# Graph layer on one NeuronCore: slot signals by threes, and rows of x and xn rebuilt on chip

## The chip, the cores and the metric

The kernel runs on one core of one Trainium2 chip. The core has five engines that run their own instruction streams and meet only at semaphores: TensorE (PE in the profile, its weight loads PEld), VectorE (DVE), ScalarE (ACT), GpSimd (POOL) and SyncE (SP), the last one used here only to issue transfers. The metric is device microseconds for one execution; lower is better.

## The reference

x has 12500 rows of 256 floats, and the graph 212500 edges, sorted by destination. What is computed:

```python
xn = _layernorm(x)
x  = x + gnn(xn, edge_weight, src, dst) + mix(xn)
x  = x + ffn(_layernorm(x))

# gnn
agg     = segment_sum(edge_val[:, None] * xn[edge_src], edge_dst, N)
support = (1.0 + eps) * xn + agg
gnn     = relu(support @ W1.T + b1) @ W2.T + b2

# mix: logmap0(proj(xn)) = s * xn for each row; then a 256 -> 768 projection with batch norm,
# relu, a linear attention over groups of 32 channels, a 512 -> 256 projection, tanh-like maps

# ffn: the 6249 rows with the largest routing weight x3 @ wr pass a gelu MLP
# (256 -> 1024 -> 256), are scaled by their weight and added to their row; x3 = _layernorm(x)
```

(In the kernel the rows that the last stage picks fill 25 groups of 256, and x3 of the text is the layer-normalized row, x2 the row before.) For each row, mix needs s·xn with the channels on the partitions, gnn needs xn itself, and the sum needs x.

## The kernel before

**Stages.** A first stage (14 groups of 7 tiles of 128 rows) normalizes x, writes xn to the DRAM tensor `xn_dram` and keeps s·xn, transposed, in the on-chip tensor `resident` (there called h0T). Then come the batch-norm statistics, from 201 us the **main loop**, from 3060 us the choice of rows (routing), and from 3164 us the **FFN** stage. The main loop has 49 passes of 2 tiles (h = 0, 1). A pass does mix and aggregation for its own two tiles, and a software-pipelined tail (GNN layers, sum, layernorm, store) for the two tiles of the pass before.

**Aggregation.** A tile has 18 slots of 128 edges, a pass 36. For a slot POOL gathers 128 rows of xn_dram by an indirect DMA (L759) into `msg[q]`, q = slot mod 18 (`RING`); DVE makes a weighted one-hot matrix `sel[q]` (L918); PE multiplies them (L1091, "an edge") and adds up in PSUM. Three semaphores tie the ring together: PE's edge waits for `sel_ready` and `msg_landed[q]`, and signals `slot_used`, once per edge; DVE signals `sel_ready` once per one-hot; POOL waits for `slot_used` ahead of each gather, DVE ahead of each one-hot. So POOL can be at most 18 slots ahead of PE.

**Order.** On PE and DVE the other work of the pass is put between edges and one-hots by two tables written by hand: `PE_AT` and `DVE_AT` give the number of the slot at which a step is put in. DVE's one-hots run 8 slots (`LEAD`) ahead of PE's edges. PE's steps: h1 (L1121, the 256 to 768 projection, three parts, `h1_done`), qkv (L1130, L1131, two halves, `s2_done`), outT (L1141), ft (L1155, one for each half, `ft_done`), supT (L1163, transposes of support), w1 (L1174), w2 (L1181). ACT reads what these leave in PSUM: L776 the squares of qkv, L847 the relu of h1, L832 supT, L839 the relu of w1. DVE reads ft at L956, w2 at L983; L977 is `take_sup` (support = (1+eps)·xn + agg), L983 to L991 `combine`, L1003 to L1006 `tail_out`.

**Loads and stores of a pass.** SP loads, for each half, 128 rows of xn (L681, for `take_sup`) and of x (L685, for `combine`), two windows of edges (L696), and stores, for each half, `pair` = (x2 + x3, x3) to `pair_dram` (L689) and x2 + x3 to `out` (L691): 10 transfers.

**FFN.** For a group POOL gathers 2 x 128 rows of 2 KB from pair_dram (L1431), PE transposes x3 (L1559) and runs the two MLP layers (L1570, L1580), DVE weighs x3 (L1510) and forms the rows, and POOL scatters them to `out` (L1445). POOL gathers two groups ahead.

## Time and profile before

| | us |
|---|---|
| median of 3 runs (lowest, highest) | 3571.83 (3571.59, 3572.38) |
| the profiled execution, its own time | 3570.14 |
| its span | 3568.5 |
| busy: PE | 2737.7 (77%) |
| busy: DVE | 1814.6 (51%) |
| busy: ACT | 1338.2 (38%) |
| busy: POOL | 1829.6 (51%) |

The profiled execution is 1.6 us over its span and 1.7 us under the median. A pass of the main loop in its middle takes 57.9 us (ACT's L776 of the first half starts at 1502.85 and again at 1560.75). No engine is busy through: the profile has to be read for waits. In a timeline row, the bracket is the engine's idle time ahead of the row and what ended it; "remote" means a signal that the profile puts to no instruction, "issue" that nothing was waited for that it shows. In rows with "xN", N instructions in succession are put together, "start us, us" is the start of the first and the time to the end of the last.

### The profile page before, as it was taken

Reading aid. Unit: us, or ns where it says so; the run is one execution under the profiler, and the core shown is the slowest. Engines: PE = TensorE matmul, PEld = TensorE weight load, DVE = VectorE, ACT = ScalarE, POOL = GpSimd, SP = SyncE. Lnnn points to the kernel's source line nnn. Section 1 sums busy time; section 2 is a strip of 40 time slices with the busy share of each in tenths; the row PEclk is TensorE's granted clock in tenths of the full one; section 3 lists DMA queues with packets and bytes.
Section 4 is the critical chain, followed back from the end, with each engine's and each line's share of the span. In section 5 each row is a group of like instructions: output and inputs, shape, how many; then the busy total and the mean of one; then the engine's idle time right before and its main releaser. Section 6 shows DMA issues by size and latency. Waiting matters only on the chain.

```text
span 3568.5 us, 41900 instructions
## 1 busy us (share of the span) xinstructions
PE 2737.7 (77%) x11618; PEld 2221.6 (62%) x11618; DVE 1814.6 (51%) x6217; ACT 1338.2 (38%) x3456; POOL 1829.6 (51%) x1958
## 2 busy tenths in 40 slices
PE   6767777777777878777777777787877777399997
PEld 5555666666665656566666666565656665288886
DVE  6635555555554646555655555464645555631111
ACT  4623443434343434344343434343434444012222
POOL 0046656565656566565656565656656565012222
PEclk9878878788888878787878888888878788669999
DMA  6423333333433333333334333433333333101111
GB/s 196 145 68 103 111 98 115 96 116 94 117 95 116 100 111 103 105 110 97 114 97 116 94 117 94 115 100 111 104 103 112 97 112 99 52 29 47 50 53 40
DMA packets 192822, 352.64 MB, mean 99 GB/s; under 512 B 52836, under 2 KB 118010, under 8 KB 192516
## 3 DMA queue, kind: packets, MB, share of 16 engines
q0 software_dynamic: 91568, 253.11, 25.2%
q1 hardware_dynamic: 95974, 92.52, 8.0%
q10 hardware_dynamic: 5072, 4.57, 0.4%
q8 instruction: 90, 1.47, 0.2%
q14 instruction: 118, 0.97, 0.1%
HBM read 292.30 MB, written 57.75 MB: 98 GB/s over the span
## 4 chain that ended last, share of the span: by engine, by line
PE 28%; another core or an unknown queue 23%; ACT 19%; DVE 15%; issue 11%; DMA 2%; POOL 1%; ACTq 0%; DVEq 0%; POOLq 0%
PE bank L1181 5%; PE qkv L1580 5%; DVE sel L918 4%; PE qkv L1131 4%; ACT work L778 3%; PE bank L1091 3%; PE bank L1183 3%; ACT work L847 3%; ACT work L776 2%; DMA resident<-pair_dram,resident 2%; PE qkv L1130 2%; ACT work L801 1%; PE bank L1378 1%; ACT work L808 1%
## 5 line engine op out<-in xcount | busy, mean ns | idle before, releaser
L759 POOL DMA_INDIRECT msg<-xn_dram,window x1764 | 1719.9, 975 | 1221.3 <-PE bank L1091 547.2
L1091 PE MATMUL bank<-msg,sel 128*128 128x256 f32 x3528 | 957.0, 400 | 167.3 <-issue 164.0
L1091 PEld LDWEIGHTS bank<-msg,sel 128*128 128x128 f32 x3528 | 671.3, 200 | 326.2 <-issue 248.4
L918 DVE TENSOR_SCALAR sel<-iota,window_dst,window 128x128 f32<-128x128 f32 x1764 | 520.8, 354 | 8.0 <-PE bank L1213 0.7
L334 DVE TENSOR_TENSOR work<-work 128x2 f32<-128x2 f32 (+2 forms) x309 | 49.1, 159 | 694.0 <-ACT work L784 424.2
L847 ACT ACTIVATE work<-bank,cols 128x256 f32<-128x256 f32 x294 | 144.2, 558 | 631.1 <-remote 613.0
L1131 PE MATMUL qkv<-mixW,work 128*128 128x128 f32 x1176 | 355.8, 405 | 0.0
L1131 PEld LDWEIGHTS qkv<-mixW,work 128*128 128x128 f32 x1176 | 312.5, 325 | 9.2 <-issue 9.2
L776 ACT ACTIVATE work<-qkv 128x768 bf16<-128x768 f32 x98 | 79.5, 811 | 634.5 <-PE qkv L1131 324.2
L1181 PE MATMUL bank<-w2T,work 128*128 128x256 f32 x392 | 199.5, 663 | 153.1 <-ACT work L839 128.4
L1155 PE MATMUL bank<-wresT,work 128*128 128x256 f32 x784 | 201.4, 401 | 146.2 <-issue 131.6
L1121 PE MATMUL bank<-resident,wqkvT 128*128 128x256 f32 x1176 | 280.6, 382 | 1.1 <-issue 1.1
L1155 PEld LDWEIGHTS bank<-wresT,work 128*128 128x128 f32 x784 | 144.9, 195 | 201.8 <-issue 169.3
L1130 PE MATMUL qkv<-ident,work 128*128 128x128 f32 x588 | 242.6, 413 | 21.8 <-ACT work L797 21.5
L1181 PEld LDWEIGHTS bank<-w2T,work 128*128 128x128 f32 x392 | 113.3, 319 | 224.9 <-ACT work L839 148.1
L1121 PEld LDWEIGHTS bank<-resident,wqkvT 128*128 128x128 f32 x1176 | 225.3, 192 | 32.6 <-issue 1.5
L1431 POOL DMA_INDIRECT resident<-pair_dram,resident x50 | 48.4, 968 | 357.4 <-DVE resident L1504 339.8
L956 DVE SCALAR_TENSOR_TENSOR work<-bank,work,bres_row 128x256 f32<-128x256 f32 x98 | 47.0, 479 | 298.2 <-remote 287.2
L1163 PE MATMUL bank<-ident,work 128*128 128x128 f32 x196 | 57.9, 354 | 176.3 <-issue 91.1
L1484 ACT ACTIVATE resident<-bank,resident 128x256 f32<-128x256 f32 x200 | 84.0, 471 | 260.5 <-PE bank L1570 259.6
L1570 PE MATMUL bank<-resident 128*128 128x256 f32 x800 | 179.4, 383 | 0.7 <-ACT resident L1476 0.7
L1580 PE MATMUL qkv<-resident 128*128 128x256 f32 x800 | 176.8, 379 | 0.0
(260 smaller groups left out, 4017.9 us busy)
## 6 DMA issues: line engine op xcount, KB each, us to landing
msg<-xn_dram,window POOLq DMA_INDIRECT x1764
pair_dram<-work SPq DMA_DIRECT2D x98, 256.0 KB
xn_dram<-work SPq DMA_DIRECT2D x14, 896.0 KB, 7.7
work<-xn_dram SPq DMA_DIRECT2D x98, 128.0 KB
work<-in_x SPq DMA_DIRECT2D x97, 128.0 KB
out<-work SPq DMA_DIRECT2D x97, 128.0 KB
work<-in_x SPq DMA_DIRECT2D x13, 896.0 KB, 5.9
window<-in_edges SPq DMA_DIRECT2D x98, 27.0 KB
```

What stands on the lines that cost most here:

```text
L759: nc.gpsimd.indirect_dma_start(out=msg[q][:, :], out_offset=None, in_=xn_dram[:, :], in_offset=bass.IndirectOffsetOnAxis(ap=window[t % WIN ...
L776: s.activation(sq_t, qkv[:, :, :, 0, :].rearrange("p r i c -> p (r i) c"), ACT.Square, accum_out=nsq[h][:, 0:1])
L847: ins = s.activation(h2T[:, k], banks[H1_BANK[q]][:, e * D:(e + 1) * D], ACT.Relu, scale=bn_a[:, k:k + 1], bias=bn_b[:, k:k + 1])
L918: v.tensor_scalar(sel[k % RING][:, :], iota[:, :], window_dst[b][:, k % SLOTS:k % SLOTS + 1], window[b][:, k % SLOTS, 2:3].bitcast(F32), A ...
L1091: te.matmul(agg[h][:, 0:D], sel[q][:, :], msg[q][:, :], start=(k % SLOTS == 0), stop=False, skip_group_check=True).then_inc(slot_used, 1)
L1121: ins = te.matmul(banks[H1_BANK[q]][:, e * D:(e + 1) * D], wqkvT[:, c, k * P:(k + 1) * P], h0T[:, c, bass.ds(i * (2 * P), 2 * P)], start=( ...
L1130: te.transpose(qkv[:, k // 2, k % 2, 0, :], lhs, ident[:, :])
L1131: ins = te.matmul(qkv[:, k // 2, k % 2, 1, :], lhs, mixW[:, k, :], start=True, stop=True)
L1155: ins = te.matmul(banks[FT_BANK[h]][:, 0:D], outT[:, c], wresT[:, c], start=(c == 0), stop=(c == 3))
L1181: te.matmul(banks[W2_BANK[h]][:, 0:D], gT[:, c, h * P:(h + 1) * P], w2T[:, c], start=(c == 0), stop=False)
L1570: ins = te.matmul(hid_banks[q][:, e * D:(e + 1) * D], fw1[:, c, k * P:(k + 1) * P], xT[f][:, c], start=(c == 0), stop=(c == C - 1))
L1580: ins = te.matmul(y_bank[:, j * D:(j + 1) * D], hT[:, k, j * P:(j + 1) * P], fw2[:, k], start=(k == 0), stop=(k == HC - 1))
```

## The change

Three things.

1. **By threes** (`TRIO = 3`). PE signals `slot_used` only with each third edge, DVE `sel_ready` only with each third one-hot, and PE, DVE, POOL and SP wait once per three slots, for the whole three.
2. **Rows on chip.** PE transposes the pass's s·xn back (`turn_row`, two 128x128 transposes for each half, ahead of supT, into the free half of its bank), and ACT scales it by 1/s into `xn_row` (`take_row`, behind L832). The loads of xn and x are gone: x is xn·std + mean, with `node_std`, `node_mean` and `node_inv` kept for each row by three small copies in each of the 14 groups of the first stage. `combine` forms xn·std + w2 (mean is added in `tail_out`).
3. **Only the result is stored.** One store of x2 + x3 for both halves of a pass; pair_dram is gone. After the main loop four small DVE operations make `token` (two floats for each row, a mean and a factor), which is stored once. The FFN stage gathers 1 KB rows of `out` and 8-byte rows of `token_dram`, 4 indirect DMAs for a group where there were 2, and DVE rebuilds x3 (two 128x256 operations) before PE transposes it.

```diff
+TRIO = 3
...
         def norm_vector(dve, stats_turn):
             def step(g, h, landed, before):
...
+                v.tensor_copy(node_mean[:, bass.ds(g * G, G)], mv[:, :, 0])
...
                 link(v.tensor_tensor(t[:, 1], var[:, 0], y[:, 0], ALU.mult))
+                v.tensor_copy(node_std[:, bass.ds(g * G, G)], t[:, 1])
...
                 v.scalar_tensor_tensor(s0, ln, 0.5, s0, ALU.mult, ALU.mult).then_inc(s0_ready, 1)
+                dve.wait_ge(s0_ready, g + 1)
+                v.tensor_copy(node_inv[:, bass.ds(g * G, G)], s0)
...
         def bn_vector(dve):
...
+            v.tensor_scalar(node_inv[:, :], node_inv[:, :], 1e-30, None, ALU.max)
...
+            v.reciprocal(node_inv[:, :], node_inv[:, :])
...
         def main_sync(sp):
-            def load_xn(i, h):
...
-            def load_x(j, h, n=P):
...
-            def store(j, h, n=P):
-                sp.wait_ge(out_ready, j * 2 + (h + 1))
-                sp.dma_start(row_range(pair_dram, j * (2 * P) + h * P, P), pair[h].rearrange("p a d -> p (a d)")
-                             ).then_inc(pair_stored[h], 16)
-                sp.dma_start(row_range(out, j * (2 * P) + h * P, n), pair[h][:n, 0]).then_inc(base_stored[h], 16)
+            def store(j):
+                sp.wait_ge(out_ready, 2 * j + 2)
+                if j < NS - 1:
+                    sp.dma_start(out[2 * j * P:2 * (j + 1) * P].rearrange("(t p) d -> p t d", p=P), base
+                                 ).then_inc(base_stored, 16)
...
+            sp.wait_ge(token_ready, 1)
+            sp.dma_start(token_dram.rearrange("(t p) k -> p t k", p=P), token[:, :, :]).then_inc(token_stored, 16)
...
         def main_pool(pool):
...
-                    pool.wait_ge(slot_used, t * SLOTS + k + 1)
+                    if k % TRIO == 0:
+                        pool.wait_ge(slot_used, (t * SLOTS + k) // TRIO + 1)
...
         def main_scalar(act):
...
+            def take_row(i, h, turned):
+                s.activation(xn_row[i % 2][h], turned, ACT.Copy, scale=node_inv[:, 2 * i + h:2 * i + h + 1]
+                             ).then_inc(row_ready, 1)
...
             def tail_supT(j, h):
...
+                if j + 1 < NS:
+                    take_row(j + 1, h, banks[SUP_BANK[h]][:, D:2 * D])
...
         def main_vector(dve, stats_turn):
...
             def edge(i, k):
-                dve.wait_ge(slot_used, i * STEP_SLOTS + k + 1)
+                if k % TRIO == 0:
+                    dve.wait_ge(slot_used, (i * STEP_SLOTS + k) // TRIO + 1)
...
-                                ).then_inc(sel_ready, 1)
+                if k % TRIO == TRIO - 1:
+                    ins.then_inc(sel_ready, 1)
...
             def take_sup(i, h):
...
-                dve.wait_ge(xnin_landed[h], i * 16 + 16)
+                dve.wait_ge(row_ready, i * 2 + (h + 1))
...
             def combine(j, h, link):
...
-                dve.wait_ge(xin_landed[h], j * 16 + 16)
-                v.tensor_tensor(u_row, xin[h], banks[W2_BANK[h]][:, 0:D], ALU.add).then_inc(w2_read, 1)
+                v.scalar_tensor_tensor(u_row, xn_row[j % 2][h], node_std[:, t:t + 1], banks[W2_BANK[h]][:, 0:D],
+                                       ALU.mult, ALU.add).then_inc(w2_read, 1)
...
             def tail_out(j, h, link):
...
-                link(v.tensor_tensor(pair[h][:, 0], x2b[h], pair[h][:, 1], ALU.add))
+                link(v.scalar_tensor_tensor(base[:, h], x2b[h], node_mean[:, t:t + 1], x3[:, h], ALU.add, ALU.add))
...
         def main_tensor(pe):
             def edge(i, k):
...
-                pe.wait_ge(sel_ready, i * STEP_SLOTS + (k + 1))
+                if k % TRIO == 0:
+                    pe.wait_ge(sel_ready, (i * STEP_SLOTS + k) // TRIO + 1)
...
-                          skip_group_check=True).then_inc(slot_used, 1)
+                if k % TRIO == TRIO - 1:
+                    ins.then_inc(slot_used, 1)
...
+            def turn_row(i, h, to):
+                t = 2 * i + h
+                for c in range(C):
+                    ins = te.transpose(to[:, c * P:(c + 1) * P], h0T[:, c, t * P:(t + 1) * P], ident[:, :])
+                return ins
...
             def tail_supT(j, h):
...
+                if j + 1 < NS:
+                    turn_row(j + 1, h, banks[SUP_BANK[h]][:, D:2 * D])
...
         def ffn_pool(pool):
             def gather(g, f):
...
-                        out=pairs[f][j].rearrange("p a d -> p (a d)"), out_offset=None, in_=pair_dram[:, :],
+                        out=pairs[f][j][:, 0], out_offset=None, in_=out[:, :],
+                        in_offset=bass.IndirectOffsetOnAxis(ap=gather_id[f][:, j:j + 1], axis=0)
+                    ).then_inc(pair_landed[f], 16)
+                    nc.gpsimd.indirect_dma_start(
+                        out=sel_mk[f][:, j], out_offset=None, in_=token_dram[:, :],
...
             def weigh(g, f):
...
+                for j in range(2):
+                    ins = v.tensor_scalar(pairs[f][j][:, 1], pairs[f][j][:, 0], sel_mk[f][:, j, 0:1], sel_mk[f][:, j, 1:2],
+                                          ALU.subtract, ALU.mult)
+                ins.then_inc(normed, 1)
...
             def turn(g, f):
-                pe.wait_ge(pair_landed[f], g * 16 + (32 - 16 * f))
+                pe.wait_ge(normed, g + 1)
```

How the order of instructions moves, at three places. In these listings [waits ...] names the semaphores that an instruction waits for.

PE around the second ft of a pass (edges are L1091), before:

```order
L1091 MATMUL bank<-msg,sel 128x256 [waits msg_landed6,sel_ready]
L1091 MATMUL bank<-msg,sel 128x256 [waits msg_landed7,sel_ready]
L1091 MATMUL bank<-msg,sel 128x256 [waits msg_landed8,sel_ready]
L1141 MATMUL bank<-ident,work 128x128 [waits ft_read,om_ready]
L1141 MATMUL bank<-ident,work 128x128 x3
L1091 MATMUL bank<-msg,sel 128x256 [waits msg_landed9,sel_ready]
L1091 MATMUL bank<-msg,sel 128x256 [waits msg_landed10,sel_ready]
L1155 MATMUL bank<-wresT,work 128x256 [waits h2_ready,outT_ready]
L1155 MATMUL bank<-wresT,work 128x256 x3
L1091 MATMUL bank<-msg,sel 128x256 [waits msg_landed11,sel_ready]
```

and after (edges are L1105 there, ft is L1171):

```order
L1105 MATMUL bank<-msg,sel 128x256 [waits msg_landed6,sel_ready]
L1105 MATMUL bank<-msg,sel 128x256 [waits msg_landed7]
L1105 MATMUL bank<-msg,sel 128x256 [waits msg_landed8]
L1157 MATMUL bank<-ident,work 128x128 [waits ft_read,om_ready]
L1157 MATMUL bank<-ident,work 128x128 x3
L1105 MATMUL bank<-msg,sel 128x256 [waits msg_landed9,sel_ready]
L1105 MATMUL bank<-msg,sel 128x256 [waits msg_landed10]
L1171 MATMUL bank<-wresT,work 128x256 [waits h2_ready,outT_ready]
L1171 MATMUL bank<-wresT,work 128x256 x3
L1105 MATMUL bank<-msg,sel 128x256 [waits msg_landed11]
```

The instructions keep their places; only the edges of slots 0, 3, 6, ... mod 18 wait for one-hots, and only those of 2, 5, 8, ... signal, so the three that hold q = 9, 10, 11 are signalled behind ft, with q = 11.

PE around supT at the end of a pass, before:

```order
L1091 MATMUL bank<-msg,sel 128x256 [waits msg_landed0,sel_ready,sup_ready]
L1163 MATMUL bank<-ident,work 128x128 [waits outT_ready,sup_ready]
L1163 MATMUL bank<-ident,work 128x128
L1091 MATMUL bank<-msg,sel 128x256 [waits msg_landed1,sel_ready]
L1163 MATMUL bank<-ident,work 128x128 [waits ft_read,sup_ready]
L1163 MATMUL bank<-ident,work 128x128
L1130 MATMUL qkv<-ident,work 128x128 [waits v_read,h2_ready]
```

and after (the transposes of `resident` at L1178 are turn_row):

```order
L1105 MATMUL bank<-msg,sel 128x256 [waits msg_landed0,sel_ready,sup_ready]
L1178 MATMUL bank<-ident,resident 128x128 [waits outT_ready,sup_ready]
L1178 MATMUL bank<-ident,resident 128x128
L1187 MATMUL bank<-ident,work 128x128 x2
L1105 MATMUL bank<-msg,sel 128x256 [waits msg_landed1]
L1178 MATMUL bank<-ident,resident 128x128 [waits ft_read,sup_ready]
L1178 MATMUL bank<-ident,resident 128x128
L1187 MATMUL bank<-ident,work 128x128 x2
L1146 MATMUL qkv<-ident,work 128x128 [waits v_read,h2_ready]
```

Four transposes more stand between the last edges and the first half's qkv (L1130, after: L1146).

POOL in a group of the FFN stage, before:

```order
L231 ISA [waits y_ready]
L231 REGISTER_ALU [waits ids_staged]
L1431 DMA resident<-pair_dram,resident 128x512 x2
L1445 DMA out<-resident 12500x256 x2
L231 ISA [waits y_ready]
```

and after:

```order
L239 ISA [waits y_ready]
L239 REGISTER_ALU [waits ids_staged]
L1463 DMA resident<-out,resident 128x256
L1467 DMA resident<-token_dram,resident 128x2
L1463 DMA resident<-out,resident 128x256
L1467 DMA resident<-token_dram,resident 128x2
L1481 DMA out<-resident 12500x256 x2
L239 ISA [waits y_ready]
```

Two gathers of 8-byte rows stand between and behind the two large ones, ahead of the scatters.

## Rows read from the trace of the kernel before

**Rows 1.** Waits, whole span; engine, line, ended by: us in all, times, longest.

```profile
ACT work L847 <- remote: 613.0, 49, 16.1
...
ACT work L776 <- remote: 310.3, 48, 18.3
```

**Rows 2.** Timeline of one pass, PE; start, length, line, operation, [idle before].

```profile
1506.53 2.07 PE L1181 MATMUL bank<-w2T,work 128*128 128x256 f32 x4 [2.80 <-ACT work L839]
...
1518.43 2.75 PE L1091 MATMUL bank<-msg,sel 128*128 128x256 f32 x12
...
1524.20 1.89 PE L1121 MATMUL bank<-resident,wqkvT 128*128 128x256 f32 x8
...
1535.63 1.99 PE L1155 MATMUL bank<-wresT,work 128*128 128x256 f32 x8 [1.54 <-issue]
...
1549.63 0.69 PE L1163 MATMUL bank<-ident,work 128*128 128x128 f32 x2 [1.70 <-DVE work L977]
...
1553.53 0.63 PE L1131 MATMUL qkv<-mixW,work 128*128 128x128 f32 x2
```

**Rows 3.** Timeline of the same pass, ACT.

```profile
1502.85 0.81 ACT L776 ACTIVATE work<-qkv 128x768 bf16<-128x768 f32 x1 [5.39 <-remote]
...
1548.33 1.02 ACT L847 ACTIVATE work<-bank,cols 128x256 f32<-128x256 f32 x2 [12.76 <-remote]
...
1560.75 0.81 ACT L776 ACTIVATE work<-qkv 128x768 bf16<-128x768 f32 x1 [6.80 <-remote]
```

**Rows 4.** Timeline of the same pass, POOL.

```profile
1525.98 1.28 POOL L759 DMA_INDIRECT msg<-xn_dram,window  x1 [0.30 <-issue]
1528.74 0.94 POOL L759 DMA_INDIRECT msg<-xn_dram,window  x1 [1.48 <-PE bank L1091]
...
1544.28 0.94 POOL L759 DMA_INDIRECT msg<-xn_dram,window  x1 [0.30 <-issue]
1547.68 0.95 POOL L759 DMA_INDIRECT msg<-xn_dram,window  x1 [2.45 <-remote]
...
1557.82 0.95 POOL L759 DMA_INDIRECT msg<-xn_dram,window  x1 [0.30 <-issue]
```

**Rows 5.** Timeline of the same pass, DVE: one-hots (L918) and the read of ft.

```profile
1530.31 0.95 DVE L918 TENSOR_SCALAR sel<-iota,window_dst,window 128x128 f32<-128x128 f32 x3
...
1536.49 1.88 DVE L918 TENSOR_SCALAR sel<-iota,window_dst,window 128x128 f32<-128x128 f32 x7
...
1547.40 0.48 DVE L956 SCALAR_TENSOR_TENSOR work<-bank,work,bres_row 128x256 f32<-128x256 f32 x1 [6.49 <-remote]
```

**Rows 6.** Timeline of the first pass, ACT.

```profile
262.29 1.02 ACT L847 ACTIVATE work<-bank,cols 128x256 f32<-128x256 f32 x2 [4.55 <-remote]
```

**Rows 7.** Timeline of 250 to 275 us, SP.

```profile
265.99 0.33 SPq L681 DMA_DIRECT2D work<-xn_dram  x1
```

**Rows 8.** Groups of instructions with their forms: busy us, mean ns of one.

```profile
L985 DVE SCALAR_TENSOR_TENSOR work<-work 128x256 f32<-128x256 f32 x98 | 47.5, 485 | 3.5
...
L983 DVE TENSOR_TENSOR work<-work,bank 128x256 f32<-128x256 f32 x98 | 40.5, 413 | 4.7 <-PE bank L1183 4.5
...
L408 DVE TENSOR_SCALAR work<-work 128x7 f32<-128x7 f32 x14 | 2.4, 172 | 0.5
```

**Rows 9.** Timeline of an FFN group, POOL.

```profile
3314.66 0.96 POOL L1431 DMA_INDIRECT resident<-pair_dram,resident  x1 [0.31 <-issue]
```

**Rows 10.** Timeline of the same group, DVE.

```profile
3318.24 0.43 DVE L1510 CUSTOM_DVE_ANT_0 resident<-resident,wr_row 128x256 f32<-128x256 f32 x1 [5.69 <-DMA resident<-pair_dram,resident]
```

**Rows 11.** Timeline of the same group, PE.

```profile
3318.26 0.66 PE L1559 MATMUL bank<-ident,resident 128*128 128x128 f32 x4 [0.88 <-DMA resident<-pair_dram,resident]
...
3333.60 0.66 PE L1559 MATMUL bank<-ident,resident 128*128 128x128 f32 x4 [0.88 <-DMA resident<-pair_dram,resident]
```

**Rows 12.** Windows: us, busy of PE, PEld, DVE, ACT, POOL, granted clock, DMA.

```profile
1504.00:1516.00 12.00, 9.47 (x25) 6.22 (x26) 7.74 (x21) 6.58 (x13) 5.77 (x7) 0.50 0.22 66
```

**Rows 13.** Timeline of the end of routing, POOL.

```profile
3164.47 0.95 POOL L1431 DMA_INDIRECT resident<-pair_dram,resident  x1 [98.13 <-DVE resident L1504]
```

109 lines of the change are left out of this document (58 added, 51 removed).

## The prediction, made blind

> **What bounds the kernel now.** I read the list of waits first, then one pass of the main loop engine by engine, since 49 passes of 57.9 us make up four fifths of the time. The list [rows 1] puts 613 us of ACT's idle time ahead of L847 and 310 us ahead of L776 to "remote", with 49 and 48 cases, once a pass each. A signal whose sender is not shown is suspicious, so I looked for who should have sent it. In the timeline of PE the second ft of the pass ends at 1535.63 + 1.99 = 1537.62 [rows 2]; its reader, DVE's L956, starts at 1547.40 [rows 5], 9.8 us later, and ACT's L847 at 1548.33 [rows 3], though h1 was done long before. The first qkv ends at 1553.53 + 0.63 = 1554.16 [rows 2]; its reader, ACT's L776, starts at 1560.75 [rows 3], 6.6 us later. So PE has done the work and the reader doesn't learn of it. That is 16.4 us of a pass.
>
> What ends these holds stands in POOL's timeline [rows 4]. Gathers follow each other every 1.25 us (0.95 and a gap of 0.30). POOL's unbroken run ends at 1544.28 + 0.94 = 1545.22, and DVE reads 2.2 us after; the next run ends at 1557.82 + 0.95 = 1558.77, and ACT reads 2.0 us after. An earlier, shorter hold has the same form: run ended at 1525.98 + 1.28 = 1527.26, and the next gather, waiting for a PE signal, at 1528.74. My reading: while POOL issues gather upon gather, PE's signals get out late, and they get out 1.5 to 2.2 us after POOL stops for want of slots. POOL stops when it is 18 slots ahead of the last edge whose signal it has seen. The critical path of a pass thus runs through POOL's credits, and it is these that the change alters. Transfers of SP are not the cause: in the first pass ACT's L847 starts at 262.29 behind 4.55 us of "remote" [rows 6], and SP's first load comes only at 265.99 [rows 7].
>
> **Part 1, signals by threes.** The run that ends at 1545.22 contains the gather that the signal of edge 28 released: 28 + 18 = 46. With the change the edges 27 and 28 belong to an incomplete three (27 to 29; edge 29 stands behind ft), so POOL may go only to slot 26 + 18 = 44. It stops two gathers earlier, 2 x 1.25 = 2.5 us, and the hold with it. Against that, the restart after the earlier hold needs a whole three: up to 0.5 us later. So 2.0 us at least; if the three 24 to 26 is caught by the hold too, three gathers more, 2.5 + 3 x 1.25 - 0.5 = 5.8 us. The run before the second hold has the same number of free slots as before, so I give it nothing. In the row the signals before slot 27 are in time, so I stay near the lower end: 3.0 us a pass. 47 passes have this form: **-141 us** (from -94 to -273).
>
> What waits longer: an edge whose number is 0 mod 3 now waits for the one-hot two further. Slot 21 needs one-hot 23, the first of the three at 1530.31, and slot 27 needs one-hot 29, the first of the row at 1536.49 [rows 5], ready at 1536.84. Then come edges 27 and 28 (0.43) and ft starts at 1537.3 in place of 1535.63: 1.7 us late. It ends at 1539.3, and its reader gets the signal at about 1544.4 (1547.40 less 3.0) by the hold. So this costs nothing as long as the hold covers it; without cover it costs 47 x 1.7 = 80 us, which is in the rivals. Behind PE's waiting edge are queued ft, six edges and h1, whose readers are all in the same hold.
>
> The signals that PE no longer gives cost PE nothing: twelve edges in a row, each with a signal, take 2.75 us, eight h1 matmuls with one signal take 1.89 us [rows 2], which is a pitch of 0.215 us for both ((2.75 - 0.38) / 11 and (1.89 - 0.38) / 7). The Trainium skill (TensorE: Matmul & The Clock Gate, "The cost: per-tile semaphore tail") says that increments serialize at 26.3 ns each; 24 fewer in a pass would give an estimate of 0.63 us, 30 us in all, and the sum would be 30 us lower. The trace does not agree: 0.215 us either way.
>
> **Part 2, rows on chip.** Four transposes a pass: the two of a supT take 0.69 us [rows 2], so 1.4 us of PE in a pass. They stand ahead of the first qkv, which ends 6.6 us before it is read, so the second hold covers them (price without cover: 47 x 1.4 = 66 us). take_row on ACT is like half of L847's pair, at most 0.51 us [rows 3], and stands behind L832 in the same cover. On DVE `combine` changes from the form of L983 to that of L985, 413 to 485 ns [rows 8], tail_out likewise; 0.07 us a pass can reach the path: +3 us. The loads of xn and x go, which nobody waited for in that pass: 0. In the first stage three copies of 0.17 us (L408) [rows 8] a group lie on DVE's chain; two can stand beside ACT's work: 14 x 0.25 = +3.5 us. The operations for `token`, reciprocal and maximum: +1.6 us.
>
> **Part 3, one store, and the FFN.** The stores of pair had no waiter: 0. In the FFN stage a group has two more indirect DMAs. One takes 0.96 + 0.31 = 1.27 us of POOL [rows 9], and the last of them is now what DVE waits for: +2.5 us. Its landing is shorter, since before 256 KB landed 2.6 us after POOL had finished (3315.62 to 3318.24 [rows 9, 10]) and now 1 KB; no row shows so small a gather, so I bound it by no shortening and by half, 0 to -1.3 us, and take -0.9. DVE's two operations ahead of PE's transposes are each like L983 to L985: +0.9 us. Together **+2.5 us** (2.1 to 3.4). Is that on the path? PE's period is 15.34 us [rows 11], and it idles only 0.88 us, ahead of L1559, for that very landing. Yes, in full: 23 groups x 2.5 = **+58 us**. The first group has it too, +3.4 (no landing saved).
>
> **Sum.** Against the profiled execution: 3570.14 - 141 + 58 + 3.4 + 3.5 + 3 + 1.6 = 3498.6; the median lies 1.7 us higher: **3500 us**. The costs apart from the loop's gain are +70 us. The case's own range, from the bounds: 3360 to 3555.
>
> **The rivals.**
>
> **A, slower: the loop gains nothing.** POOL's stop is not what ends the holds but goes with it, or the later ft takes back what the earlier stop gives. Then only the costs stay: 3571.8 + 70 = 3642. It decides from the point where the gain of a pass is under 70 / 47 = 1.5 us. For it: it takes only 1.5 us of disagreement in a hold of 9.8; the 1.7 us of the one-hots are nearly that. Against it: three holds in one pass end at 1.5 to 2.2 us after a stop.
>
> **B, slower too: TensorE's clock falls in every FFN group.** In the main loop PE stood idle for 2.80 us ahead of 1506.53 [rows 2], and the granted clock from 1504 to 1516 was 0.50 [rows 12], the lower of its two levels (1.2 against 2.4 GHz). PE's idle time in a group goes from 0.88 to about 3.4 us. If the clock falls there and comes back some 10 us later, about 10 us of matmuls take twice as long: +5 us a group, 23 x 5 = +115: 3615.
>
> **C, faster: the lateness shrinks with the number of signals or transfers.** I cannot say why signals are late. If they stand in a queue whose length counts, a third of them leaves a third of the second hold too: 6.6 x 2/3 = 4.4 us, 47 x 4.4 = 207: 3293. The first pass [rows 6, 7], late with hardly a transfer, speaks against the transfers, not against the signals.
>
> **D, much faster: the lateness goes altogether.** Then POOL is the bound, 36 x 1.25 = 45 us and some 2 us to start again, 47 for 57.9: 3571.8 - 47 x 10.9 + 70 = 3130. Nothing in the rows calls for it.
>
> **E: the small rows are slow to store.** POOL stands idle 98.13 us before the first gather of the FFN [rows 13], which covers the store of 12544 rows of 8 bytes if that takes less; beyond it each microsecond is added. I put that at 3590 and above. The Trainium skill (DMA: Bandwidth & Descriptors, "Specifications") names 512 B as the least transfer for line rate and a read-modify-write below it; no row shows a transfer of 8 bytes. By that rule the sum would still be 3500 unless 100 KB took 98 us.
>
> **How the numbers follow.** Forecast 0.48, A 0.20, B 0.10, C 0.13, D 0.06, E 0.03. The range of 8 in 10 reaches to C below and to A above, 3285 to 3650, and leaves out D and the tails. A measurement tells 0.2%, 7 us, from no change. Faster by more: the forecast's case but for 0.03 of it, C and D, 0.62; the same 0.05; slower (A, B, E and the forecast's upper tail) 0.33.
>
> **What would show it.** Right: a pass of about 54.9 us; POOL's run before the hold of ft two gathers shorter, the reader of ft still 2 us behind POOL's last gather; ACT's L776 still 6 us behind qkv; an FFN period of 17.8 us with a clock of 1.00. Wrong: readers that start right behind PE (C, D), a pass of 57 us or more (A), a clock under 1.00 in the FFN windows (B), an idle time over 98 us of POOL with the token store as its end (E).

## The result, and the profile after

| | us |
|---|---|
| the changed kernel, median of 10 runs (lowest, highest) | 3586.8 (3578.3, 3604.8) |
| the kernel before, median of 10 runs (lowest, highest) | 3571.0 (3567.1, 3575.1) |
| ratio | 1.0051, 95% interval 1.0034 to 1.0068 |
| profiled executions, spans | 3568.5 before, 3590.9 after |

The change made the kernel 0.5% slower, where 3500 us and 2% faster were forecast. The 22.4 us between the two spans divide as follows, by first and last rows of the stages: up to the first norms of the main loop (ACT's L776, after: L777) +1.3; from there to the last norms of the loop 2796.4 before, 2738.4 after, **-58.0**; from there to the first weighing of the FFN stage +5.6; the 24 periods of FFN groups 363.3 before, 442.6 after, **+79.3**; the end -5.8. Passes now take 55.2 to 60.8 us, before 55.9 to 58.2. So the loop gained, but 1.2 us a pass and not 3.0, and the FFN stage lost more than forecast.

One pass of the changed kernel, which begins with ACT's L777 at 1539.67. PE (ft is L1171, supT L1187, turn_row L1178, qkv L1147, an edge L1105; beside [rows 2]):

```profile
1566.82 0.70 PE L1105 MATMUL bank<-msg,sel 128*128 128x256 f32 x2 [2.29 <-DVE sel L929]
...
1574.30 1.89 PE L1171 MATMUL bank<-wresT,work 128*128 128x256 f32 x8
...
1584.21 0.44 PE L1178 MATMUL bank<-ident,resident 128*128 128x128 f32 x2 [1.74 <-DVE work L989]
...
1586.47 0.39 PE L1147 MATMUL qkv<-mixW,work 128*128 128x128 f32 x2
```

DVE, the read of the second ft, beside [rows 5]:

```profile
1581.96 0.48 DVE L968 SCALAR_TENSOR_TENSOR work<-bank,work,bres_row 128x256 f32<-128x256 f32 x1 [4.54 <-remote]
```

ACT, beside [rows 3] (L854 reads h1, L837 supT; L831 is take_row):

```profile
1539.67 0.81 ACT L777 ACTIVATE work<-qkv 128x768 bf16<-128x768 f32 x1 [6.32 <-remote]
...
1582.28 1.02 ACT L854 ACTIVATE work<-bank,cols 128x256 f32<-128x256 f32 x2 [9.80 <-remote]
...
1586.63 0.38 ACT L837 ACTIVATE work<-bank 128x256 f32<-128x256 f32 x1 [2.38 <-remote]
1586.91 0.47 ACT L831 ACTIVATE work<-bank,node_inv 128x256 f32<-128x256 f32 x1
1589.51 0.38 ACT L837 ACTIVATE work<-bank 128x256 f32<-128x256 f32 x1 [2.13 <-remote]
...
1595.34 0.81 ACT L777 ACTIVATE work<-qkv 128x768 bf16<-128x768 f32 x1 [4.99 <-remote]
```

POOL, beside [rows 4]:

```profile
1578.93 0.95 POOL L760 DMA_INDIRECT msg<-xn_dram,window  x1 [0.30 <-issue]
1582.25 0.94 POOL L760 DMA_INDIRECT msg<-xn_dram,window  x1 [2.38 <-PE bank L1105]
...
1592.26 0.95 POOL L760 DMA_INDIRECT msg<-xn_dram,window  x1 [0.30 <-issue]
1596.14 0.94 POOL L760 DMA_INDIRECT msg<-xn_dram,window  x1 [2.94 <-remote]
```

In this pass the form is the one that the prediction read out of the kernel before. ft ends at 1574.30 + 1.89 = 1576.19, is read at 1581.96, and POOL's run ended at 1579.88: a hold of 5.8 us instead of 9.8, released 2.1 us after POOL's last gather. qkv ends at 1586.86 and is read at 1595.34, 2.1 us after the end of POOL's next run at 1593.21: a hold of 8.5 us instead of 6.6. An edge waits for a one-hot at 1566.82, for 2.29 us, and again ahead of ft, where edge 27 starts as the first one-hot of a row of seven is ready (PE, then DVE):

```profile
1573.33 1.13 PE L1105 MATMUL bank<-msg,sel 128*128 128x256 f32 x4 [1.49 <-issue]
```

```profile
1572.94 1.99 DVE L929 TENSOR_SCALAR sel<-iota,window_dst,window 128x128 f32<-128x128 f32 x7
```

The pass shown is one of the kind with a long hold, and the kernel before has nearly only such passes. Over 46 passes of each trace, ft ended on average at +35.1 us of the pass before and at +40.1 after, and was read at +44.5 and +42.4: the mean hold fell from 9.4 to 2.3 us, and in half of the passes it is under 1 us. So the reader gains 2.1 us, while PE itself is 5.0 us later with ft. The list of waits of the changed kernel, beside [rows 1] (L809 reads what PE transposes ahead of ft), has less late h1, some lateness ahead of ft, and edges that wait for one-hots:

```profile
ACT work L854 <- remote: 247.5, 26, 19.3
...
PE bank L1105 <- DVE sel L929: 157.7, 65, 7.3
...
ACT work L809 <- remote: 72.2, 13, 13.2
```

The timeline of the FFN stage, beside [rows 9, 10, 11]; L1467 is the gather of small rows, L1545 the new normalization, L1599 the transposes of x3, L1620 an MLP layer. POOL:

```profile
3309.71 0.94 POOL L1467 DMA_INDIRECT resident<-token_dram,resident  x1 [0.30 <-issue]
```

DVE:

```profile
3312.10 0.74 DVE L1545 TENSOR_SCALAR resident<-resident 128x256 f32<-128x256 f32 x2 [7.05 <-DMA resident<-token_dram,resident]
```

PE in the timeline of the same stretch:

```profile
3294.04 1.11 PE L1599 MATMUL bank<-ident,resident 128*128 128x128 f32 x4 [2.89 <-DVE resident L1545]
...
3312.90 0.66 PE L1599 MATMUL bank<-ident,resident 128*128 128x128 f32 x4 [3.02 <-DVE resident L1545]
3313.39 8.76 PE L1620 MATMUL qkv<-resident 128*128 128x256 f32 x32
...
3331.97 0.66 PE L1599 MATMUL bank<-ident,resident 128*128 128x128 f32 x4 [2.91 <-DVE resident L1545]
3332.46 7.07 PE L1620 MATMUL qkv<-resident 128*128 128x256 f32 x32
```

and the windows of the same stage (us, busy of PE, PEld, DVE, ACT, POOL, granted clock, DMA share, GB/s):

```profile
3200.00:3290.00 90.00, 75.23 (x339) 64.25 (x339) 18.12 (x65) 19.45 (x45) 28.63 (x31) 0.96 0.10 29
3430.00:3500.00 70.00, 60.06 (x242) 50.57 (x240) 12.62 (x45) 14.82 (x35) 20.94 (x22) 0.85 0.09 26
```

PE stands idle for 2.9 to 3.0 us ahead of L1599, 0.88 before, and 32 matmuls of L1620 take 7.07 us in some groups and 8.76 in others: the granted clock is 0.96 to 0.85, not 1.00. But for the first two, groups take 17.4 us where it does not fall and 18.6 to 20.8 where it does; the mean of all 24 periods is 18.4.

### The profile page after: what moved, and what is told of

It reads as the page before. It is cut to its first block, busy times and chain, and to the rows that moved or that the text cites. A ratio compares the mean times of both kernels' runs of the same rounds, so it can differ in the third digit from the quotient of the medians.

```text
span 3590.9 us, 40688 instructions
## 1 busy us (share of the span) xinstructions
PE 2732.8 (76%) x11814; PEld 2219.6 (62%) x11814; DVE 1851.9 (52%) x6315; ACT 1381.3 (38%) x3554; POOL 1906.3 (53%) x2008
## 4 chain that ended last, share of the span: by engine, by line
PE 32%; DVE 20%; another core or an unknown queue 17%; ACT 16%; issue 9%; POOL 2%; DMA 2%; ACTq 0%; DVEq 0%; POOLq 0%
PE bank L1105 7%; PE qkv L1620 5%; DVE sel L929 4%; PE bank L1137 4%; ACT work L779 3%; PE bank L1205 3%; PE bank L1171 3%; PE qkv L1147 2%; ACT work L777 2%; PE bank L1207 2%; ACT work L854 2%; DMA resident<-token_dram,resident 1%; PE qkv L1146 1%; PE bank L1409 1%
## 5 line engine op out<-in xcount | busy, mean ns | idle before, releaser
L760 POOL DMA_INDIRECT msg<-xn_dram,window x1764 | 1748.8, 991 | 1136.8 <-issue 468.6
L1105 PE MATMUL bank<-msg,sel 128*128 128x256 f32 x3528 | 983.8, 413 | 230.3 <-DVE sel L929 157.7
L1105 PEld LDWEIGHTS bank<-msg,sel 128*128 128x128 f32 x3528 | 691.7, 207 | 377.5 <-DVE sel L929 179.6
L854 ACT ACTIVATE work<-bank,cols 128x256 f32<-128x256 f32 x294 | 148.9, 556 | 594.0 <-PE bank L1137 295.0
L342 DVE TENSOR_TENSOR work<-work 128x2 f32<-128x2 f32 (+1 forms) x260 | 41.7, 160 | 609.4 <-ACT work L785 415.8
L1137 PE MATMUL bank<-resident,wqkvT 128*128 128x256 f32 x1176 | 318.5, 420 | 1.1 <-issue 1.1
L1171 PE MATMUL bank<-wresT,work 128*128 128x256 f32 x784 | 221.4, 432 | 72.6 <-ACT work L809 45.0
L1147 PE MATMUL qkv<-mixW,work 128*128 128x128 f32 x1176 | 265.5, 330 | 0.0
L777 ACT ACTIVATE work<-qkv 128x768 bf16<-128x768 f32 x98 | 79.4, 810 | 478.8 <-remote 267.2
L1205 PE MATMUL bank<-w2T,work 128*128 128x256 f32 x392 | 160.5, 550 | 128.6 <-ACT work L846 128.6
L1463 POOL DMA_INDIRECT resident<-out,resident x50 | 47.9, 959 | 375.9 <-DVE resident L1539 357.2
L1171 PEld LDWEIGHTS bank<-wresT,work 128*128 128x128 f32 x784 | 166.9, 218 | 119.0 <-ACT work L809 56.8
L1147 PEld LDWEIGHTS qkv<-mixW,work 128*128 128x128 f32 x1176 | 233.8, 247 | 5.6 <-issue 5.5
L1146 PE MATMUL qkv<-ident,work 128*128 128x128 f32 x588 | 194.5, 331 | 21.2 <-ACT work L798 20.1
L1620 PE MATMUL qkv<-resident 128*128 128x256 f32 x800 | 203.1, 419 | 0.0
L1620 PEld LDWEIGHTS qkv<-resident 128*128 128x128 f32 x800 | 169.6, 215 | 27.2
L1610 PEld LDWEIGHTS bank<-resident 128*128 128x128 f32 x800 | 154.0, 193 | 22.7 <-issue 1.1
```

The source lines that it names most:

```text
L760: nc.gpsimd.indirect_dma_start(out=msg[q][:, :], out_offset=None, in_=xn_dram[:, :], in_offset=bass.IndirectOffsetOnAxis(ap=window[t % WIN ...
L777: s.activation(sq_t, qkv[:, :, :, 0, :].rearrange("p r i c -> p (r i) c"), ACT.Square, accum_out=nsq[h][:, 0:1])
L854: ins = s.activation(h2T[:, k], banks[H1_BANK[q]][:, e * D:(e + 1) * D], ACT.Relu, scale=bn_a[:, k:k + 1], bias=bn_b[:, k:k + 1])
L1105: ins = te.matmul(agg[h][:, 0:D], sel[q][:, :], msg[q][:, :], start=(k % SLOTS == 0), stop=False, skip_group_check=True)
L1137: ins = te.matmul(banks[H1_BANK[q]][:, e * D:(e + 1) * D], wqkvT[:, c, k * P:(k + 1) * P], h0T[:, c, bass.ds(i * (2 * P), 2 * P)], start=( ...
L1146: te.transpose(qkv[:, k // 2, k % 2, 0, :], lhs, ident[:, :])
```

## The experiments

Ratios are to the kernel before, run on the same chip. "ft read" is the mean time of DVE's read of the second ft from the start of the pass, over the passes of the profiled execution: 44.5 us before, 42.4 in the changed kernel; the mean pass is 57.95 and 56.75 us. A signal's lateness is the time from the end of PE's work to the start of its reader.

### Which part does what

**The threes alone**, in the kernel before:

```diff
-                pe.wait_ge(sel_ready, i * STEP_SLOTS + (k + 1))
+                if k % TRIO == 0:
+                    pe.wait_ge(sel_ready, (i * STEP_SLOTS + k) // TRIO + 1)
...
-                          skip_group_check=True).then_inc(slot_used, 1)
+                if k % TRIO == TRIO - 1:
+                    ins.then_inc(slot_used, 1)
```

(and the other waits on the two semaphores as in the change).

> The kernel before with the signals by threes alone (slot_used and sel_ready); loads, stores and the FFN stage as before. Theory S (a pass is set by where POOL stops; what the threes give, 2.3 us up to the reader of the second ft, stays until the end of the pass, and the loss after it comes from the four transposes more): 2.3 us a pass, 47 x 2.3 = 108, so about 3463 us, pass 55.7 us. Theory W (the loss after ft comes from the threes themselves, through coarser credits and edges that wait for one-hots, 158 us of PE's idle time in the changed kernel): the same 1.2 us a pass as in the changed kernel, about 3514 us, pass 56.8 us.

Measured: 3501.9 us, ratio 0.981 (0.979 to 0.982), mean pass 56.5 us, ft read 42.9. Nearer to W than to S: the threes alone give 1.5 us a pass where 3.0 were forecast, so most of the shortfall of the loop lies in them.

**The rest alone**, in the changed kernel:

```diff
-TRIO = 3
+TRIO = 1
```

> The changed kernel with TRIO = 1: rows of x and xn rebuilt on chip, one store, the new FFN stage, but a signal for each slot. Theory S: POOL's stop is where it was, so ft is read at +44.6 us of the pass as before, and the four transposes cost about 1.1 us a pass (the loss behind ft in the changed kernel): 3571 + 52 + about 85 for FFN and the rest = about 3705 us, pass 59 us. Theory W: the pass stays at 57.9 us or is shorter, 3571 + 85 = 3656 us or less. A third theory, T (the loads and the larger store were what made signals late): pass under 57 us and a time under 3610.

Measured: 3651.8 us, ratio 1.023 (1.022 to 1.025), mean pass 58.1 us, FFN groups as in the changed kernel. Rebuilding the rows and dropping 7 of 10 transfers in a pass changes the loop by +0.1 us a pass. T falls, and so does S's price of 1.1 us for the transposes. Of the 84 us between the spans 75 lie behind the loop, 6 in it. Inside the pass more moves than the total shows: ft ends at +41.8 us (35.1 before) and is then read within 1 us in 36 of 47 passes, and the lateness stands ahead of it, at ACT's read of the transposes that ft needs (10.3 us in all and 3 times in the kernel before):

```profile
ACT work L809 <- remote: 270.3, 35, 12.7
```

So the +0.1 us is what shifts in both directions leave over. It does not show that the transposes cost nothing where they stand.

**The changed loop with the old FFN stage**:

```diff
+                sp.dma_start(rows[:, :, 0:D], base).then_inc(pair_stored, 16)
+                sp.dma_start(rows[:, :, D:2 * D], x3).then_inc(pair_stored, 16)
...
-                        out=pairs[f][j][:, 0], out_offset=None, in_=out[:, :],
+                        out=pairs[f][j].rearrange("p a d -> p (a d)"), out_offset=None, in_=pair_dram[:, :],
```

(rows is the pass's part of pair_dram; token and the normalization in the FFN stage are left out).

> The changed kernel's main loop (threes, rows rebuilt on chip) with the FFN stage of the kernel before: x2 + x3 and x3 are also stored to pair_dram, two stores of 256 KB more for a pass, and a group gathers 2 KB rows with two indirect DMAs. FFN period 15.3 us again with the clock at 1.00. Theories S and W: 3587 less 79 us of FFN and 4 of token work = about 3504 us, pass 56.8 us. Theory T: the stores come back and take back the loop's gain, pass 57.5 or more, 3540 us or more.

Measured: 3495.1 us, ratio 0.980 (0.978 to 0.981), mean pass 56.4 us, FFN period 15.2 us. Faster than both kernels by 2%. The store that the change saved had no waiter, and what replaced it costs 82 us in the FFN stage (24 periods 442.6 us for 360.8).

**slot_used alone by threes**, and **sel_ready alone by threes**; each is half of the first diff above.

> The kernel before with slot_used alone by threes (PE signals each third edge; POOL, DVE and SP wait for whole threes); sel_ready stays one for each one-hot. Of the 68 us that the threes gave: if they came from fewer signals of PE and coarser credits, all of it or more, since no edge waits for a later one-hot: 3502 us or less, down to 3460. If they came from fewer signals of DVE and fewer waits of PE, nothing: about 3570.

> The other half: the kernel before with sel_ready alone by threes (DVE signals each third one-hot, PE waits once for three edges); slot_used stays one for each edge. If the threes' gain came from slot_used: 3571 us or somewhat more, at most 1.7 us a pass, 3650, since edges of slots 0 mod 3 wait for the one-hot two further. If it came from here: about 3502 us.

Measured: slot_used alone 0.981 (0.978 to 0.984), sel_ready alone 1.002 (1.001 to 1.004). The whole gain is PE's slot signal. The edges that wait for a later one-hot cost 0.2%, some 8 us, not the 1.7 us a pass that they would without cover, though PE stands idle for 137 us ahead of them (1 us before) and ft ends at +41.0 us: the hold that follows has shrunk by as much, from 9.4 to 3.2 us.

### What moves POOL's stop

**Fewer credits**, in the kernel before:

```diff
-                    pool.wait_ge(slot_used, t * SLOTS + k + 1)
+                    pool.wait_ge(slot_used, min(t * SLOTS + k + 3, NT * SLOTS + RING))
```

> The kernel before with one edit: POOL waits for two more edges than it needs to before each gather, so it is at most 16 slots ahead where it was 18. Nothing else changes. Theory S: POOL stops two gathers earlier, the second ft is read about 2.5 us earlier in the pass, and with the threes not there the gain stays: 1.2 to 2.5 us a pass, 3454 to 3515 us. If POOL's stop only goes along with the end of the hold and does not set it: fewer credits can only cost, 3571 us or more.

Measured: 0.9997 (0.9988 to 1.0006), ft read at 44.5 us, POOL's stop ahead of the reader of ft at +42.4 us as before. The expectation was wrong. Theory S can stand, if the mistake is in the arithmetic: the stop comes two slots earlier, but so does the stop before it. What lies between two stops is the number of edges signalled between them, and two credits fewer don't change it. That number was then counted in the POOL timelines. The slots (number mod 36) after whose gather POOL stood still for over 0.8 us in at least half of 44 passes, without the stops after slots 23 to 26, which lie earlier in the pass:

```
                 stops after slots       run to the ft hold   run to the qkv hold
before           33, 10, 19                13                   9
threes           32,  8, 17                12                   9
16 credits       31,  8, 17                13                   9
```

The threes take two gathers off the stop at ft (10 to 8), but one off the stop before it too (33 to 32), so the run is one gather shorter, 1.25 us. This count was made afterwards. It is near the 1.5 us a pass of the threes alone and the 1.2 of the changed kernel, but single passes do not follow it: with slot_used alone by threes ft is read at +40.2 us, 4.4 earlier, h1 2.0 us later than before, and the mean pass is 55.9 us.

**By sixes**, slot_used alone (`TRIO = 6`):

> The kernel before with slot_used by sixes (sel_ready one for each one-hot). Theory S with the run lengths counted from the profiles: before, POOL stops after slots 33, 10 and 19 (mod 36), so its runs ahead of the two holds are 13 and 9 gathers; by threes after 32, 8 and 17, runs of 12 and 9, one gather less, 1.25 us a pass. By sixes the last whole signal leaves it at slots 29, 5 and 17: runs of 12 and 12. So the first hold is 1.25 us shorter and the second 3.75 us longer: +2.5 us a pass, 47 x 2.5 = 118, ratio to before 1.033. Rival (fewer signals make each less late): a ratio at or under that of the threes, 0.981.

Measured: 3709.5 us, ratio 1.039 (1.036 to 1.041), mean pass 60.8 us; stops after slots 29 and 17 as counted, and after 5 in 26 of 44 passes, after 11 in 21. The run lengths gave 1.033, so this forecast, made ahead, was near in its total. Its two steps were 1.25 us less at ft and 3.75 more at qkv; on average ft is read 4.1 us after its end (9.4 before) and the first qkv 7.4 (6.6 before), from about 4 to about 11 by pass. Fewer signals are not better in themselves. That it is the place where the last whole group leaves POOL which counts fits these runs and is not shown by itself.

### Pauses of POOL

**Two pauses** in a pass, in the kernel before:

```diff
+                    if t % 2 == 0 and k in (6, 17):
+                        pool.wait_ge(msg_landed[k - 1], (t // 2) * (16 * TURNS) + 16)
```

> The kernel before with two pauses of POOL in a pass: ahead of the gathers of slots 6 and 17 of a pass's first tile POOL waits until its own last gather has landed (some 2 us each). The first lies where POOL's run stands when the second ft ends, the second where the first qkv ends. Theory S (PE's signals come out only once POOL stops gathering): ft is read at about +37 us of the pass where it was +44.6, and the qkv hold shrinks from 6.6 us to about 3; the pass falls to 50 to 54 us, 3195 to 3390 us. Rival N (the lateness is PE's own and POOL's stop only goes with its end): nothing gained, and POOL loses 4 us of the 13 it has to spare: 3571 to 3670 us.

**Two waits for the late signals themselves**:

```diff
+                    if t % 2 == 0 and k == 6 and t > 0:
+                        pool.wait_ge(ft_done, t)
+                    if t % 2 == 0 and k == 17:
+                        pool.wait_ge(s2_done, t + 1)
```

> The kernel before with two waits more of POOL in a pass: ahead of the gather of slot 6 of a pass's first tile it waits for ft_done of the pass before, ahead of slot 17 for s2_done of the first qkv. So POOL stops for as long as these very signals need. Theory S: they come some 1.5 to 2.2 us after POOL has stopped, the readers too; the pass falls to 50 to 54 us, 3195 to 3390 us. Rival N: the signals come as late as before, POOL stands still for up to 9.8 and 6.6 us, of which it has 13 to spare: 3571 to 3800 us.

Measured: 0.969 (0.964 to 0.974) with both, 3446.0 and 3438.6 us beside 3549.1 for the kernel before on that chip. Extra waits made the kernel 3.1% faster. One pass of the second kernel (it begins at 1613.77; L763 is the gather, L1159 ft, L960 its reader, L836 reads supT, L780 is the norms). POOL:

```profile
1647.98 0.95 POOL L763 DMA_INDIRECT msg<-xn_dram,window  x1 [0.30 <-issue]
1650.60 0.94 POOL L763 DMA_INDIRECT msg<-xn_dram,window  x1 [1.67 <-remote]
...
1663.14 0.95 POOL L763 DMA_INDIRECT msg<-xn_dram,window  x1 [0.30 <-issue]
```

PE in the timeline of the same pass:

```profile
1646.53 1.99 PE L1159 MATMUL bank<-wresT,work 128*128 128x256 f32 x8 [1.63 <-ACT work L812]
```

DVE in the timeline of the same stretch, the read of ft:

```profile
1651.59 0.48 DVE L960 SCALAR_TENSOR_TENSOR work<-bank,work,bres_row 128x256 f32<-128x256 f32 x1
```

ACT in the same stretch:

```profile
1659.16 0.38 ACT L836 ACTIVATE work<-bank 128x256 f32<-128x256 f32 x1 [4.25 <-remote]
1662.73 0.38 ACT L836 ACTIVATE work<-bank 128x256 f32<-128x256 f32 x1 [3.18 <-remote]
...
1666.40 0.81 ACT L780 ACTIVATE work<-qkv 128x768 bf16<-128x768 f32 x1 [3.19 <-remote]
```

ft ends at 1648.52, POOL's gather at 1648.93; POOL waits for this very signal and goes on at 1650.60, and the reader, behind four one-hots that DVE makes first, starts at 1651.59, +37.8 us of the pass where it was +44.6. This pass takes 52.6 us. Then POOL gathers eleven times and supT, done at 1654.14 and 1655.85, is read at 1659.16 and 1662.73, late again. The size was off: 3195 to 3390 us were expected, and the mean pass is 55.1 us. Of 46 passes 31 take 52 to 56.5 us and 15 take 57 to 59. In 10 of the long ones ft itself ends late, after +39 us, where it is at +35 in most of the short ones, and in 5 the third part of h1 is read 14 us after its end. In the run with plain pauses the passes go from 45.0 us, which is POOL's own 36 x 1.25, to 65.2.

**A pause where no signal is due**:

```diff
+                    if t % 2 == 0 and k == 1:
+                        pool.wait_ge(msg_landed[k - 1], (t // 2) * (16 * TURNS) + 16)
```

> A control: the kernel before with one pause of POOL in a pass, of the same kind as the two in the run with pauses, but ahead of the gather of slot 1 of a pass's first tile, about 5 us before the second ft ends, where no critical signal waits. Theory S: the run up to the hold of ft is not shortened but delayed, so the pass is up to 2 us longer: a ratio of 1.00 to 1.026. If slowing POOL anywhere is what helps (less contention): a ratio under 0.99.

Measured: 0.994 (0.992 to 0.996), between the two, so neither expectation was met. ft read came down to 36.5 us, although no pause stood at ft, and the second supT was read at 54.6 us (51 before). So a stop right at ft is not needed: ft ended when POOL was at the first to fourth gather of its run (at the seventh before) and was read 3.0 us later, behind other work of DVE, with POOL gathering on. The lateness came back with the long run after it (the first supT was read 13 us after its end).

**A pause ahead of every sixth gather**, with the same wait:

> The kernel before, where POOL waits ahead of every sixth gather until its last one has landed (some 2 us, six times a pass), wherever it stands. Theory S with the run length (a signal is late only if it comes when POOL has already issued some five gathers without a stop): ft, h1 and qkv are read right behind PE, under 1 us in most passes; a pass is then POOL's own 36 x 1.25 + 6 x 2 = 57 us less what of it was waiting before, 53 to 57 us, a ratio of 0.93 to 0.99. If length is not what counts: the holds stay at 9.8 and 6.6 us and the pauses cost 12 us on top of them: a ratio over 1.03.

Measured: 1.0023 (1.0014 to 1.0033), mean pass 58.0 us. In one pass (from 1606.33; L1158 ft, L1124 h1, L959 and L850 their readers), PE:

```profile
1644.72 1.89 PE L1158 MATMUL bank<-wresT,work 128*128 128x256 f32 x8
...
1654.62 3.23 PE L1124 MATMUL bank<-resident,wqkvT 128*128 128x256 f32 x8
```

DVE in the timeline of the same stretch, the read of ft:

```profile
1646.65 0.48 DVE L959 SCALAR_TENSOR_TENSOR work<-bank,work,bres_row 128x256 f32<-128x256 f32 x1 [0.87 <-PE bank L1158]
```

ACT in the same stretch:

```profile
1657.95 1.02 ACT L850 ACTIVATE work<-bank,cols 128x256 f32<-128x256 f32 x2 [14.41 <-PE bank L1124]
```

POOL in the same stretch:

```profile
1642.64 0.95 POOL L762 DMA_INDIRECT msg<-xn_dram,window  x1 [0.30 <-PE bank L1094]
1645.70 0.95 POOL L762 DMA_INDIRECT msg<-xn_dram,window  x1 [2.11 <-DMA msg<-xn_dram,window]
```

ft ends at 1646.61 and is read at 1646.65, h1 ends at 1657.85 and is read at 1657.95: on time, during the first gather of a run and behind the second, with POOL gathering on. Over 46 passes ft, h1 and supT are on time (0.04 to 0.4 us on average). The first qkv, which ends at the sixth gather of a run, is read 1.7 us late in 43 of them. The list of waits of this kernel names instead

```profile
ACT work L850 <- PE bank L1124: 851.6, 91, 15.8
...
PE bank L1094 <- DMA msg<-xn_dram,window: 451.2, 546, 3.1
```

PE now waits for gathered rows, since a pass of POOL is 45 us and six pauses of 2.1 us, 57.6. All but one hold are gone, and the pauses have taken their place. The time that was expected, a ratio of 0.93 to 0.99, was missed for that.

The length of the run can be checked over all 18 traces, for the second ft and each case in which its reader stood idle. Where ft ended while POOL stood still or was within the first six gathers of a run, it was read within 0.5 us in 267 of 273 cases; from the seventh gather on, in 3 of 306. The number is not the same for every signal: the first qkv was never read within 0.5 us when it ended at the fourth gather or later (642 cases). What sets it no run shows.

**Threes and two waits**, then **three waits** (also one for h1_done, for the first of h1's three parts, ahead of slot 34), then the three waits in the hybrid:

> The kernel before with slot_used by threes and the two waits of POOL for ft_done and s2_done together. Theory S: the waits decide where POOL stops, so the threes can add little to their 0.969: a ratio of 0.955 to 0.970. If the two gains add up: 0.950.

> The kernel before with three waits of POOL in a pass: for h1_done ahead of slot 34, for ft_done ahead of slot 42 and for s2_done ahead of slot 53. In the run with two waits 53 us passes alternate with 57 to 59 us passes, and these have POOL's stop for h1 late or not at all. Theory S: nearly all passes are at 53 us: 47 x 2 = 94 us less than with two waits, a ratio to before of 0.94 to 0.955. If the long passes have another reason: 0.965 to 0.975 as with two waits.

> The changed kernel's main loop with the FFN stage of before (the hybrid, 0.979) and the three waits of POOL. If waits and threes add up: 0.93. If the waits decide alone where POOL stops: the same ratio as the three waits alone.

Measured: 0.973 (0.971 to 0.975), 0.973 (0.968 to 0.977) and 0.990 (0.987 to 0.993). None is better than the two waits alone, and the gains don't add up. With three waits the long passes did not go (mean 55.5 us). That does not clear h1: the added wait is for its first part, and in 12 of the 16 long passes of 46 it is the third part that is read late, by 14 to 15 us. A wait for the third part was not tried. For the hybrid with three waits neither expectation was met; its mean pass is 57.7 us. In 30 of 46 passes it takes over 56.5 us, and in all of these ft itself ends after +39 us, so a signal ahead of ft is late there; why just here stays open.

### The clock in the FFN stage

In the changed kernel PE issues matmuls of zeros while it waits, 11 and then 5 in a group:

```diff
             def turn(g, f):
-                pe.wait_ge(normed, g + 1)
                 after(pe, xT_ready, g)
+                for _ in range(5):
+                    te.matmul(banks[0][:, 0:D], zeros[:, :], fw2[:, 0, :], start=True, stop=True)
+                pe.wait_ge(normed, g + 1)
```

> The changed kernel, where PE issues 11 matmuls of zeros (128x256, 2.4 us at the higher clock) in each FFN group while it waits for the normalized rows; they write a bank that the transposes overwrite. If the granted clock falls because PE stands idle for 2.9 us: the clock stays at 1.00, each group takes 17.4 us where the mean was 18.4, 24 x 1.0 = 25 us less than the changed kernel, about 3562 us. If the clock falls for another reason, or the extra matmuls are in the way: the changed kernel's 3587 or more.

> The changed kernel with filler matmuls of zeros in each FFN group, 5 in place of 11: the 11 took 4.9 us by the trace, longer than PE's wait of 2.9, so 5 take about 2.2 us. If the clock is what makes a group longer than 17.4 us: clock 1.00, each group 17.4 us, 25 us less than the changed kernel, about 3562 us (ratio to before 0.998). If not: groups of 18.4 us on average as without fillers, 3587.

Measured: with 11, 3591.8 us; the trace shows 22 matmuls in 4.91 us, two for each that the program names, longer than the wait, and groups of 19.0 us. So the second expectation was met, because the extra matmuls are in the way. With 5, 3561.9 us, ratio 0.997 (0.996 to 0.999); the windows of the FFN stage:

```profile
3200.00:3290.00 90.00, 84.89 (x399) 73.05 (x399) 19.08 (x68) 19.96 (x46) 31.10 (x33) 1.00 0.10 31
...
3430.00:3500.00 70.00, 66.50 (x314) 57.46 (x313) 14.45 (x53) 15.78 (x37) 23.30 (x24) 1.00 0.10 30
```

PE in the timeline of the same stretch:

```profile
3304.07 2.32 PE L1597 MATMUL bank<-resident,zeros 128*128 128x256 f32 x10
3307.15 0.66 PE L1601 MATMUL bank<-ident,resident 128*128 128x128 f32 x4 [0.76 <-DVE resident L1545]
...
3324.53 0.66 PE L1601 MATMUL bank<-ident,resident 128*128 128x128 f32 x4 [0.75 <-DVE resident L1545]
```

clock 1.00 throughout, a period of 17.4 us, 25 us less than the changed kernel, as expected. Useless work of 2.3 us a group turned the changed kernel from 0.5% slower into 0.3% faster.

## Why the prediction was wrong

**The reading of the bound was right.** "While POOL issues gather upon gather, PE's signals get out late, and they get out 1.5 to 2.2 us after POOL stops": in the pass of the changed kernel shown 2.1 us at both holds, with the two waits 1.7 us after POOL's last gather, and with a pause each sixth gather only the first qkv is late. The runs in which POOL alone got more waits show that its gathers hold the signals, since nothing else was changed. What the reading missed is that the length of the run matters and not only its end; the early pause, the sixth-gather run and the count over all traces show that.

**Part 1, the step that failed.** It took "two gathers earlier, 2 x 1.25 = 2.5 us" at the stop and "up to 0.5 us later" for the restart after the earlier hold, and then chose 3.0. Measured: -58 us over the loop, 1.2 us a pass, where -141 was forecast, and 1.5 us a pass with the threes alone. So the term that failed is the price of the earlier stop, and 2.0 was no lower bound. Why it is worth less is in part argued. The earlier stop also moves, by one slot (33 to 32), so the run between the stops is one gather shorter, 1.25 us and not 2.5; the run with sixes, priced by such counts, came out at 1.039 for 1.033. Against the sum's form, one hold made shorter and all else kept, stands that the lateness moves: in the changed kernel ft is read 2.1 us earlier on average, near the 2.5 and 3.0 of the forecast, but PE ends ft 5.0 us later, and the second supT is read at +52.4 us where it was +51.3. At the end of the pass 1.2 us are left.

**The later one-hots** were rightly taken as covered: +0.2% alone. Their size was a little low: the rows of PE have two matmuls for each that the program names, so edges 27 and 28 take 0.86 us and not 0.43, and ft would be 2.1 us late.

**Signals cost PE nothing** was right in effect, though the "twelve edges" of the row are six, with six signals (and the eight matmuls of h1 four): the gain of slot_used by threes was not the signals' own time, since by sixes, with still fewer, the kernel is 3.9% slower.

**Part 2** was right in its total: +0.1 us a pass for transposes, take_row and all loads together, 0 forecast beside 3 us; the first stage cost 1.3 us, where 3.5 were forecast. That the second hold covers the transposes is not shown, since the holds themselves moved in the run with the rows alone. In the pass of the changed kernel shown the second hold is 1.9 us longer, and supT's two readers are 2.88 us apart.

**Part 3** had the right path and was too low because the sum took a clock of 1.00. PE's wait grew by 2.1 us, 2.5 forecast, which makes a group of 17.4 us, 17.8 forecast; the last small gather landed 1.45 us after POOL had finished with it (3310.65 to 3312.10), 2.62 before. But to the wait came the clock: 24 periods cost 79 us more, of which 24 x 2.1 = 50 are the wait and 29 the clock; with the short fillers the same 24 periods take 413 us, 29.6 less.

**The rivals.** A named the point that decided: under 1.5 us a pass the kernel is slower. The loop gained 1.2. B happened in part: the clock fell in most groups, to 0.85 to 0.96 on average, for 29 us and not 115. C and D did not come: without the transfers the loop is as long as before, and with still fewer signals, by sixes, it is longer. E did not show: the token store of 98 KB landed 25.2 us after its issue, and POOL's wait ahead of the first FFN gather is 98.19 us, 98.13 before. The case's own range is not what its bounds give at the upper end: a gain of 94 us and an FFN term of 3.4 us a group make 3568, not 3555; the measured time lies above both.

Spans against the sum: +22.4 us measured, -71.5 forecast, 94 apart. The loop's gain missed by 83, the FFN periods by 21 (79 for 58), and the small terms, 11.5 forecast and 1.1 measured, gave 10 back.

## What to carry to other kernels

A ring with credits stops where the last signalled slot leaves it. To price a change of granularity, count the slots between one stop and the next, and not the distance to one of them: by this count two credits fewer are worth nothing (1.000 measured), threes one gather (0.981), sixes minus two (1.039). Then look at all passes and not at one: a wait that is made shorter can come back ahead of another reader. When readers wait for a signal whose work is long done, look at what another engine does without a break meanwhile, and try to make it stop on purpose; two waits more were the best version here. Before work is moved onto an engine's only idle gap, ask what the gap does to the clock, and whether the store that is saved had a waiter at all.

## What was not expected of the hardware

PE's semaphore signals reach their readers late, 9.8 us in the kernel before and up to 15 us for h1 with three waits, while GpSimd issues indirect DMAs in an unbroken run. With a pause of some 2 us ahead of every sixth gather all but one come in time. Why is not shown by any run here, and none tells whether it is the issuing on GpSimd or the transfers under way that hold them, since every pause stopped both. In a hold of the changed kernel supT's readers follow each other by 2.88 us. And the granted clock fell in FFN groups with 2.9 us of idle PE, not in all of them, and stayed at 1.00 when 2.3 us of that were filled with matmuls of zeros.
